# The neighbour counts on GpSimd, and the narrowing of the adjacency shared out anew

## The edit

GpSimd adds the pieces of a chunk, as 32-bit words that hold four bytes each; the first addition of a chunk takes the first two pieces together, so it makes 15 where VectorE had a copy and 15 additions. There are two accumulators, used in turn. ScalarE narrows the pieces with even numbers, VectorE those with odd ones. GpSimd's reduction over partitions (`largest(0)`) stands ahead of its 15th piece, and its additions of the bias to the saved sums come behind all counts. VectorE adds the self edges two pieces later in its loop.

```diff
@@ -52,6 +52,7 @@
     SLOT = [0, 2, 6, 0, 2, 6, 4, 2]
     FIRST_TILE = 2
     STATS_AHEAD = 4
+    DIAGONAL_BEHIND = 3
     RESTARTED = {2: 0, 3: 1, 4: 2, 5: 3, 7: 5}
     EARLY = 7
     Y_BANKS = 4
@@ -87,7 +88,7 @@
         chunk_bytes = words(big, 0, NC * CW)
         adj8 = chunk_bytes.bitcast(u8).rearrange("p (c j n) -> p c j n", c=NC, j=NT)
         adj_units = chunk_bytes.bitcast(f8).rearrange("p (c j n) -> p c j n", c=NC, j=NT)
-        adj16 = chunk_bytes.bitcast(u16).rearrange("p (c j n) -> p c j n", c=NC, j=NT)
+        adj32 = chunk_bytes.bitcast(i32).rearrange("p (c j n) -> p c j n", c=NC, j=NT)
         feat32 = feat[:, :].rearrange("p (j f) -> p j f", j=NT)
         parts = feat[:, :].bitcast(f16).rearrange("p (j h f) -> p j h f", j=NT, h=2)
         T_all = words(big, Y_WORDS + NT * CH // 2, NT * F).rearrange("p (c k n) -> p c k n", c=NC, k=FB)
@@ -138,8 +139,9 @@
         rz = acc_words[:, 48:56].rearrange("p (s t) -> p s t", s=2)
         t_col = acc_words[:, 64:64 + NT]
 
-        acc = acc_words[:, :].bitcast(u16).rearrange("p (j n) -> p j n", j=PANELS)
-        count8 = acc[:, 0, :].bitcast(u8)
+        count_words = [acc_words[:, :], words(work, 9216 + 2 * F, PANELS * CH // 4)]
+        acc32 = [t.bitcast(i32).rearrange("p (j n) -> p j n", j=PANELS) for t in count_words]
+        acc16 = [t.bitcast(u16).rearrange("p (j n) -> p j n", j=PANELS) for t in count_words]
         ident16 = sb("ident16", [P, P], f16)
         ident32 = sb("ident32", [P, P], f32)
         ident8 = sb("ident8", [P, P], u8)
@@ -312,19 +314,23 @@
 
         def by_act(n):
 
-            return n % 4 != 3
+            return n % 2 == 0
 
         def casts_of(n):
 
-            return n // 4 * 3 + n % 4 + 1 if by_act(n) else n // 4 + 1
+            return n // 2 + 1
 
         def act_casts(n):
 
-            return n // 4 * 3 + min(n % 4, 3)
+            return (n + 1) // 2
 
         def dve_casts(n):
 
-            return n // 4
+            return n // 2
+
+        def counts_of(n):
+
+            return n // GROUPS * (GROUPS - 1) + max(n % GROUPS, 1)
 
         def piece_slot(n):
 
@@ -645,7 +651,26 @@
                 x_t = x_slots[c % 3][:, t, :]
                 nc.gpsimd.tensor_tensor(x_t, hs32[:, t % 2, :], x_t, ALU.add).then_inc(residual_added, 1)
 
-            largest(0)
+            def count(n):
+
+                c, g = n // GROUPS, n % GROUPS
+                for m in ((n - 1, n) if g == 1 else (n,)):
+                    pool.wait_ge(cast_act if by_act(m) else cast_dve, casts_of(m))
+                total = acc32[c % 2]
+                if g == 1:
+                    wait(pool, count_ready, c - 1)
+                    before = adj32[:, c, 0:PANELS, :]
+                else:
+                    pool.wait_ge(count_step, counts_of(n) - 1)
+                    before = total
+                nc.gpsimd.tensor_tensor(total, before, adj32[:, c, g * PANELS:(g + 1) * PANELS, :], ALU.add)\
+                  .then_inc(count_step, 1)
+
+            for n in range(PIECES):
+                if n == 14:
+                    largest(0)
+                if n % GROUPS > 0:
+                    count(n)
             pool.wait_ge(bias_in, 16)
             for k, i in enumerate(SAVED):
                 pool.wait_ge(half_saved, (k + 1) * TPC)
@@ -1105,21 +1130,9 @@
                 nc.vector.tensor_copy(ident8[:, :], ident16[:, :]).then_inc(consts_ready, 1)
                 dve.wait_ge(consts_ready, 4)
 
-            def count(n):
-
-                c, g = n // GROUPS, n % GROUPS
-                dve.wait_ge(cast_act if by_act(n) else cast_dve, casts_of(n))
-                tile = adj16[:, c, g * PANELS:(g + 1) * PANELS, :]
-                wait(dve, count_step, n)
-                if g == 0:
-                    ins = nc.vector.tensor_copy(acc[:, :, :], tile)
-                else:
-                    ins = nc.vector.tensor_tensor(acc[:, :, :], acc[:, :, :], tile, ALU.add)
-                ins.then_inc(count_step, 1)
-
             def self_edges(n):
 
-                dve.wait_ge(count_step, n + 1)
+                dve.wait_ge(count_step, counts_of(n))
                 j = n % GROUPS * PANELS
                 if j + PANELS < NT:
                     on_diagonal(j, PANELS, ALU.add).then_inc(diag_done, PANELS)
@@ -1129,10 +1142,11 @@
 
             def counted(c):
 
-                dve.wait_ge(count_step, (c + 1) * GROUPS)
-                ch.link(nc.vector.tensor_tensor(acc[:, 0, :], acc[:, 0, :], acc[:, 1, :], ALU.add))
+                total = acc16[c % 2][:, 0, :]
+                dve.wait_ge(count_step, (c + 1) * (GROUPS - 1))
+                ch.link(nc.vector.tensor_tensor(total, total, acc16[c % 2][:, 1, :], ALU.add))
                 wait(dve, deg_done, c)
-                nc.vector.tensor_copy(counts16, count8).then_inc(count_ready, 1)
+                nc.vector.tensor_copy(counts16, total.bitcast(u8)).then_inc(count_ready, 1)
 
             def degrees(c):
 
@@ -1198,12 +1212,12 @@
                     if g == 3:
                         degree_columns(c - 1)
                 if not by_act(n):
-                    if n == 4 * GROUPS + 3:
+                    if n == 4 * GROUPS + 1:
                         dve.wait_ge(lncol_ready, NC)
                         dve.wait_ge(h0_done, NT)
-                    if n in (6 * GROUPS + 3, 7 * GROUPS + 3):
-                        dve.wait_ge(cast_act, act_casts(n - 3))
-                        dve.wait_ge(cast_dve, dve_casts(n - 3))
+                    if n in (6 * GROUPS + 1, 7 * GROUPS + 1):
+                        dve.wait_ge(cast_act, act_casts(n - 1))
+                        dve.wait_ge(cast_dve, dve_casts(n - 1))
                     dve.wait_ge(piece_in[piece_slot(n)], piece_turn(n) * 16)
                     nc.vector.tensor_copy(adj8[:, c, g * PANELS:(g + 1) * PANELS, :], piece[piece_slot(n)])\
                       .then_inc(cast_dve, 1)
@@ -1216,14 +1230,13 @@
                         means(tile // TPC)
                 if c > 0 and g in (5, 6, 7, 8):
                     y0_low(c - 1, g - 5)
-                if n > 0:
-                    count(n - 1)
-                    if (n - 1) % GROUPS // 2 == (n - 1) // GROUPS and n > PANELS:
-                        self_edges(n - 1)
-                    if g == 0:
-                        counted(c - 1)
-            count(PIECES - 1)
-            self_edges(PIECES - 1)
+                m = n - DIAGONAL_BEHIND
+                if m >= PANELS and m % GROUPS // 2 == m // GROUPS:
+                    self_edges(m)
+                if g == 0 and c > 0:
+                    counted(c - 1)
+            for m in range(PIECES - PANELS, PIECES):
+                self_edges(m)
             counted(NC - 1)
             degrees(NC - 1)
             degree_columns(NC - 1)
```

## The computation

```python
def _L0_gnn_ref(x, adj, weightr, weightd, bias):
    A = adj + jnp.eye(N, dtype=adj.dtype)
    deg = A.sum(axis=1)
    dinv = jnp.where(deg > 0, jax.lax.rsqrt(deg), 0.0)
    A = A * dinv[:, None] * dinv[None, :]
    R = x[:SIZE_U] @ weightr
    D = x[SIZE_U:] @ weightd
    h = jnp.concatenate([R, D], axis=0)
    out = A @ h + bias
    return jax.nn.leaky_relu(out, negative_slope=LEAKY_SLOPE)
...
h = jnp.maximum(_layernorm(x, axis=-1), 0.0)
x = x + _L0_gnn_ref(h, adj, L0_gnn_weightr, L0_gnn_weightd, L0_gnn_bias)
```

## Baseline

| What | Value |
|---|---|
| time, median of 3 runs | 2102.14 us (2102.1 to 2105.17) |
| span of the profiled execution | 2102.1 us |
| its own time | 2102.1 us |
| TensorE busy | 2051.7 us (98%) |
| VectorE busy | 1326.2 us (63%) |
| ScalarE busy | 1012.7 us (48%) |
| GpSimd busy | 53.8 us (3%) |
| DMA moved | 288.25 MB, mean 137 GB/s |

### One profiled run, no edit

How to read it: one execution, slowest core, us unless ns; L and a number is a source line. 1 busy time by engine, 2 the same in 40 slices (tenths; PEclk the granted TensorE clock), 3 DMA queues, 4 the chain that set the end, 5 groups by cost and what they waited for, 6 DMA issues and landing times.

```text
span 2102.1 us, 26133 instructions
## 1 busy us (share of the span) xinstructions
PE 2051.7 (98%) x10560; PEld 1495.1 (71%) x10560; DVE 1326.2 (63%) x2040; ACT 1012.7 (48%) x1333; POOL 53.8 (3%) x88
## 2 busy tenths in 40 slices
PE   5999999999999999999999999999999999999998
PEld 4888875555545555554455588888888888888887
DVE  6854540000044232343548899999999999999674
ACT  6755340000021010100104679787878788787873
POOL 0011340000000000000000000000000000000000
PEclk9999999999999999999999999999999999999999
DMA  9998352011212222301157546354434444451200
GB/s 381 357 349 303 113 189 59 25 36 33 89 51 76 45 80 81 118 31 61 61 127 299 159 156 222 123 184 157 170 144 180 162 143 178 145 201 66 100 21 11
DMA packets 102393, 288.25 MB, mean 137 GB/s; under 512 B 45184, under 2 KB 52096, under 8 KB 85760
## 3 DMA queue, kind: packets, MB, share of 16 engines
q1 hardware_dynamic: 95888, 274.52, 37.6%
q10 hardware_dynamic: 6384, 12.06, 1.7%
HBM read 245.11 MB, written 33.06 MB: 132 GB/s over the span
## 4 chain that ended last, share of the span: by engine, by line
PE 93%; DVE 2%; DMA 2%; ACT 1%; issue 1%; SPq 0%; POOL 0%; DVEq 0%; ACTq 0%
PE ps L1822 41%; PE ps L1733 32%; PE ps L1593 10%; PE ps L1750 7%; PE ps L1792 2%; PE ps L1671 1%; PE ps L1699 1%; PE ps L1660 1%; DMA work<-in_adj_t 1%; DMA feat<-in_adj 1%; ACT big L683 1%; DMA big<-in_adj_t 0%; DVE feat L1426 0%; ACT work L683 0%; DVE big L1507 0%
## 5 line engine op out<-in xcount | busy, mean ns | idle before, releaser
L1733 PE MATMUL ps<-big,feat 128*128 128x512 fp8e4 x3072 | 668.6, 380 | 4.2 <-DVE feat L1246 4.2
L1733 PEld LDWEIGHTS ps<-big,feat 128*128 128x128 f16 x3072 | 300.9, 98 | 365.7 <-DVE feat L1246 4.9
L1822 PE MATMUL ps<-big,work 128*128 128x257 f32 x2048 | 450.9, 381 | 4.9 <-ACT work L961 4.9
L1822 PE MATMUL ps<-big 128*128 128x257 f32 x2048 | 449.4, 380 | 2.6 <-ACT big L961 2.6
L1822 PEld LDWEIGHTS ps<-big,work 128*128 128x128 f32 x2048 | 388.4, 190 | 60.8 <-issue 4.8
L1822 PEld LDWEIGHTS ps<-big 128*128 128x128 f32 x2048 | 388.3, 190 | 58.7 <-ACT big L961 3.4
L1593 PE MATMUL ps<-feat,big 128*128 128x256 f16 x2048 | 224.8, 273 | 0.0
L1593 PEld LDWEIGHTS ps<-feat,big 128*128 128x128 fp8e4 x2048 | 199.9, 98 | 23.4
L683 ACT ACTIVATE big<-big 128x2048 bf16<-128x2048 f32 (+1 forms) x124 | 182.2, 1487 | 13.3 <-DMA big<-in_adj_t 13.2
L953 ACT ACTIVATE big<-feat,uv_sb 128x512 f32<-128x512 f32 x256 | 163.3, 710 | 23.4 <-PE ps L1822 23.4
L953 ACT ACTIVATE work<-feat,uv_sb 128x512 f32<-128x512 f32 x256 | 163.4, 713 | 16.5 <-PE ps L1822 16.4
(11 more groups left out here) (165 smaller groups left out, 1368.5 us busy)
## 6 DMA issues: line engine op xcount, KB each, us to landing
big<-in_adj_t SPq DMA_DIRECT2D x64, 1024.0 KB, 4.8
feat<-in_adj SPq DMA_DIRECT2D x56, 1024.0 KB, 6.8
big<-in_adj_t SPq DMA_DIRECT2D x80, 512.0 KB, 9.4
feat<-h_spill SPq DMA_DIRECT2D x31, 512.0 KB, 4.5
work<-in_adj_t SPq DMA_DIRECT2D x27, 512.0 KB, 6.9
x_spill<-work SPq DMA_DIRECT2D x24, 512.0 KB, 2.7
h_spill<-work SPq DMA_DIRECT2D x24, 512.0 KB, 3.6
feat<-in_adj_t SPq DMA_DIRECT2D x21, 512.0 KB, 8.0
```

Of the source, the lines that this page charges most:

```text
L1733: ins = mm(ps[:, bank + f, :], parts[:, j, h, f * P:(f + 1) * P], adj_units[:, c, j, :], start=(fresh and h == 0), stop=(end and h == 1), ...
L1822: ins = mm(ps[:, 4 * s + t, 0:YW], quads[k % RING][:, jj, t * P:(t + 1) * P], Yb[:, j, s, :], start=(j == 0), stop=(j == NT - 1), skip_gro ...
```

## A guess before measuring

TensorE was taken to bound the kernel, with time to win only from its gaps in the load; 5 us gained early minus 1.5 returned at the load's end gives 3.5 us, hence 2098.5 us, range 2092 to 2106.

## Measured

The kernel now needs 0.63% more time.

| What | Before | After |
|---|---|---|
| time, median of 4 runs | 2102.12 us | 2116.78 us |
| lowest to highest | 2101.75 to 2105.17 | 2115.42 to 2117.15 |
| ratio (95% interval) | 1 | 1.0063 (1.0049 to 1.0077) |
| span of the profiled execution | 2102.1 us | 2115.0 us |
| VectorE, ScalarE, GpSimd busy | 1326.2, 1012.7, 53.8 us | 1336.5, 983.1, 149.2 us |

The kernel became slower by 0.63%. TensorE's busy time is the same (2051.7 and 2051.6 us), so the 12.9 us by which the profiled span grew are time in which TensorE was idle.

A forecast was written before the change was run, and what follows sets the result against it.

The forecast's parts named there:

- that GpSimd, with 88 us of additions in some 200, keeps up: In the load, GpSimd's 120 additions at 0.73 us take 88 us of some 200, so GpSimd keeps up with counting.
- TensorE gets back about 5 us in the first 60 us: Early load: counts come about 4 us sooner; TensorE regains 3 to 4 us idle and 1 to 2 us low clock.
- The end of the load returns 1 to 2 us: Last lap, seventh to eighth degree product: 1 to 2 us of the early gain is lost again.
- VectorE stops for the degree product and holds back an earlier piece: Last lap: VectorE's stop holds back a chunk's second piece instead of the fourth, so two fewer are fetched ahead.
- GpSimd's slower last addition: End of the load: GpSimd's last addition is slower by 0.3 us, part of the 1 to 2 us returned.
- The way named for a slower end: GpSimd and VectorE slow each other, or held conversions starve buffers; load ends 5 us later: 2107 us; slower overall 0.17.
- the 3.5 us forecast: Net gain over the load: 5 us regained early minus 1.5 us returned at its end.

## Afterwards

### Why the prediction was wrong

Forecast were 2098.5 us, in a range of 2092 to 2106, and faster as the likeliest way; measured were 2116.78 us.

**The step that failed: that GpSimd, with 88 us of additions in some 200, keeps up.** It weighed GpSimd's additions alone: 120 of 0.73 us, 88 us in some 200. That was nearly right (112 additions of 0.79 or 0.82 us on the mean and 8 of 0.72, 95.8 us in all), and it was the wrong question. What counts is what stands in GpSimd's order ahead of the first chunk's last addition: a reduction over the partitions that lasts 0.38 us but is flanked by two silences of 7.7 and 7.4 us. The old order left both in idle time, one ahead of the reduction's input and one behind the reduction. The diff puts the reduction between the additions, and the forecast has no term for it. The reduction also stopped VectorE, which waited 7.19 us for its result and 5.40 us for the count, and so held back its conversions and the load; before the change it asked for the result 6.3 us after it was there. **This is the main cause of the measured outcome:** with the reduction alone left out, the changed kernel took 2104.27 us (ratio to before 1.0008, 0.9999 to 1.0018) instead of 2116.78 (ratio 1.0063, 1.0049 to 1.0077). The first degree product (TensorE's sum of a chunk's counts over the partitions) came at 41.1 us with it left out, at 53.3 us in the full change, and at 44.6 us before the change. TensorE stood for 13.0 us ahead of that product, where it had stood for 3.1, and for 4.55 us ahead of the eighth, where it had stood for 0.25: together 14.2 us more. The low clock behind the first of these waits is hardly an additional loss, since it was low there before the change too (the next 8 products took 2.06 us in both, and 1.14 us with the reduction left out). Which share the two silences and VectorE's own wait have was not separated.

**TensorE gets back about 5 us in the first 60 us: the mechanism was right, once the reduction is out of the way.** Without it TensorE did 16.90 us of work between 40 and 60 us at a granted clock of 1.00, where it had done 15.39 at 0.83. It reached the first degree product 3.4 us sooner than before the change and the seventh 5.3 us sooner (184.17 against 189.51 us).

**The end of the load returns 1 to 2 us: right in kind, too small.** The lap from the seventh to the eighth degree product, the last of the load, was 21.5 us before the change (the forecast's 21.3 is from a row that the chain of waits cuts short), 23.8 us with both parts and no reduction, and 25.8 us in the full change. Two terms made up the forecast of 1 to 2 us. The first, that VectorE stops for the degree product and holds back an earlier piece, is there: with the even split alone the lap was 22.96 us, and the 1.5 us more lie ahead of the last conversion. The second is the tail, from the last conversion to the degree product, where the forecast had only GpSimd's slower last addition, 0.3 us. It grew by 1.7 us: with GpSimd's counts alone the lap was 23.1 us and the tail 4.4 us instead of 2.7. What the forecast left out are GpSimd's additions of the bias, which now run beside VectorE's last operations and stretch them; in the old order they were over some 20 us earlier. When they were held back until the count was done, the tail fell from 4.4 to 3.0 us, which leaves the 0.3 us of the forecast.

In the full change the lap is 2.0 us longer than with the reduction left out. The tail from the last conversion is nearly the same there (218.44 to 223.05, 4.6 us); 1.8 us lie ahead of the last conversion, so the load itself had fallen behind. The code of the lap is the same, so this too comes from the late start: the load moved 300 GB/s between 40 and 60 us, 408 without the reduction. By which buffers the delay lasted until the last lap was not isolated.

**The way named for a slower end was the wrong one.** It had GpSimd and VectorE slow each other, or starved buffers, at 2107 us. They do slow each other: VectorE's conversion took 914 ns on the mean in its largest group instead of 687, and the low half of the features 943 ns on the median instead of 476. (The Trainium skill, "SBUF — State Buffer", Who interferes with whom, says that a VectorE instruction with two SBUF inputs contends with a GpSimd instruction that reads SBUF. The trace agrees: the low half is such an instruction.) How much of it falls on the path was measured only for the tail of the load, 1.4 us. Without the reduction, all of this together leaves a time that the interval does not tell from the one before (ratio 0.9999 to 1.0018), so it is not what made the change slow. The other half, that held conversions starve the load, did happen, but in the first chunk and because of the reduction.

**Where the forecast gain went.** With the reduction left out, the last product of the first layer ends at 297.47 us, 2.9 us sooner than before the change, close to the 3.5 us forecast. In part that is luck: of the 2.3 us by which the last lap grew, 1.7 are the tail, which the forecast had at 0.3, and 0.7 the pieces held back, which the split alone made 1.5. The median time, though, is not lower (2104.27 beside 2102.84). The profiled execution was the fastest of ten, with a span of 2099.2 us; four others had 2103.5 to 2105.3 us at a mean granted clock of 0.994 to 0.995 where it had 0.997. In which stretch the clock fell there no trace shows, and so whether the change without the reduction is worth 3 us stays open. With the bias held back as well the median is 2100.54 us, ratio 0.9991 (0.9981 to 1.0000).

### What to carry to other kernels

Before work is put on an engine that was nearly idle, look in the trace at the idle time on both sides of what is already there: here a reduction of 0.38 us with some 7 us of silence on either side cost nothing that shows on an idle engine, and 0.55% of the kernel in the midst of steady work. What follows from it, and was not run, is to keep such an instruction ahead of the first piece of steady work or behind the count that others wait for. Look then at who waits for its result: in this kernel VectorE waits for it before it narrows the very piece that GpSimd's last addition needs, so with the reduction moved behind the count and nothing else the two would wait for each other. And ask what the moved work displaces: here the bias additions, pushed behind the counts, landed on the one stretch where VectorE was on the path.

### What the runs showed of the hardware that was not expected

- GpSimd's change from a plain addition to the reduction over the partitions took 7.73 us, the way back 7.38 us, each put down to "issue"; without the reduction the addition stood right behind its neighbour (35.63, 35.82 us).
- GpSimd's addition of 128x256 words took 723 ns for the first addition of a chunk, which reads two pieces, and 793 or 815 ns on the mean for those that add to the accumulator, beside VectorE's work; 777 to 779 ns when VectorE narrowed one piece in four instead of one in two.
- The price of company differs by instruction. These are VectorE's rows for the low half of the features (min/median/max ns), before and after:

```profile
L1182 DVE SCALAR_TENSOR_TENSOR feat<-feat,hsc x20: 474/476/485, 55.8 to 147.8; 128x256 f16<-128x256 f32 x20
```

```profile
L1196 DVE SCALAR_TENSOR_TENSOR feat<-feat,hsc x20: 469/943/955, 64.4 to 157.2; 128x256 f16<-128x256 f32 x20
```

  The median doubled, while the conversion kept its median and had a long tail:

```profile
L1222 DVE CAST big<-big x40: 681/694/1221, 9.1 to 183.7; 128x1024 uint8<-128x1024 f32 x40
```

- After a wait of 13.0 us TensorE's granted clock was 0.50, the lower of its two levels (1.2 of 2.4 GHz), between 53 and 56 us, and between 60 and 65 it was back at 1.00:

```profile
53.00:56.00 3.00, 2.69 (x14) 2.60 (x15) 2.54 (x9) 0.47 (x1) 0.86 (x2) 0.50 0.06 11
60.00:65.00 5.00, 4.86 (x29) 4.00 (x28) 4.69 (x12) 4.84 (x11) 2.91 (x4) 1.00 0.71 232
```

  After 4.55 us it was 0.83 between 220 and 230. Shorter waits differ: after 3.09 us (before the change) and 2.67 us (the even split alone), both ahead of the first degree product, the next eight products took 2.06 and 2.05 us; after 1.22 us there (the reduction left out) they took 1.14 us at a granted clock of 1.00, and after 2.59 us ahead of the eighth, behind an unbroken stream of products, the clock stayed at 1.00. The length of the wait alone does not tell.
